# Four of 32 masks of a head moved from VectorE to ScalarE as a steep leaky line

**Trace summary.** How to read it: one execution, slowest core, us unless ns; L and a number is a source line. 1 busy time by engine, 2 the same in 40 slices (tenths; PEclk the granted TensorE clock), 3 DMA queues, 4 the chain that set the end, 5 groups by cost and what they waited for, 6 DMA issues and landing times.

```text
span 3160.4 us, 56341 instructions
## 1 busy us (share of the span) xinstructions
PE 3085.8 (98%) x16588; PEld 2020.8 (64%) x16588; DVE 2437.1 (77%) x8690; ACT 1809.5 (57%) x4758; POOL 1102.9 (35%) x2712
## 2 busy tenths in 40 slices
PE   8999999999999999999999999999999999999998
PEld 8867656655666566656666666656655666676666
DVE  4678778877887788777877787778877887787776
ACT  4465565556555655556555655565556565655554
POOL 2234324433443334334433343334333433342331
PEclk9999999999999999999999999999999999999999
DMA  9110000011011101100001000100111001111110
GB/s 222 33 25 18 22 20 19 19 23 20 19 19 23 20 19 19 23 20 14 15 18 26 18 19 19 25 19 19 19 22 20 19 19 21 27 17 26 19 25 18
DMA packets 92763, 81.25 MB, mean 26 GB/s; under 512 B 56542, under 2 KB 87977, under 8 KB 92457
## 3 DMA queue, kind: packets, MB, share of 16 engines
q1 hardware_dynamic: 91505, 77.26, 11.9%
q10 hardware_dynamic: 952, 0.37, 0.1%
HBM read 38.77 MB, written 1.47 MB: 13 GB/s over the span
## 4 chain that ended last, share of the span: by engine, by line
PE 80%; DVE 8%; ACT 5%; issue 4%; POOL 3%; ACTq 0%; DMA 0%; POOLq 0%
PE ps L687 45%; PE ps L675 16%; DVE wts L1042 5%; ACT wts L858 3%; PE ps L716 2%; PE ps L649 2%; PE ps L700 2%; PE ps L603 2%; PE ps L585 2%; PE ps L634 2%; PE ps L658 2%; PE ps L594 1%; PE ps L705 1%; DVE top L1026 1%; PE ps L625 1%
## 5 line engine op out<-in xcount | busy, mean ns | idle before, releaser
L687 PE MATMUL ps<-wts,table 128*128 128x455 f32 (+1 forms) x5120 | 2200.5, 512 | 0.0
L1042 DVE SCALAR_TENSOR_TENSOR wts<-ps,wts 128x455 f32<-128x455 f32 (+1 forms) x2560 | 1473.6, 579 | 537.9 <-ACT wts L858 526.1
L675 PE MATMUL ps<-st,spread 128*128 128x456 f32 (+1 forms) x2560 | 1372.5, 536 | 51.8 <-DVE wts L1042 45.9
L858 ACT ACTIVATE wts<-ps 128x455 f32<-128x455 f32 (+1 forms) x2560 | 1219.3, 513 | 86.5 <-PE ps L675 83.4
L687 PEld LDWEIGHTS ps<-wts,table 128*128 128x128 f32 x5120 | 940.9, 190 | 190.1 <-issue 127.1
L675 PEld LDWEIGHTS ps<-st,spread 128*128 128x128 f32 x2560 | 483.5, 189 | 457.7 <-DVE wts L1042 326.9
L443 POOL TENSOR_SCALAR stat<-top 114x1 f32<-114x1 f32 (+1 forms) x296 | 79.4, 268 | 1317.1 <-DVE top L1026 1317.1
L829 ACT ACTIVATE sc<-ps 114x128 f32<-114x128 f32 (+1 forms) x296 | 82.2, 278 | 349.0 <-PE ps L649 349.0
L833 ACT ACTIVATE cand_e<-top,stat 114x16 f32<-114x16 f32 (+1 forms) x296 | 90.9, 307 | 311.5 <-POOL stat L450 311.2
L848 ACT ACTIVATE st<-ps 128x228 fp32r<-128x228 f32 (+1 forms) x296 | 106.6, 360 | 280.6 <-PE ps L658 280.6
L459 POOL TENSOR_TENSOR parts<-sc,parts 114x128 f32<-114x128 f32 (+1 forms) x296 | 135.3, 457 | 83.3 <-ACT parts L840 74.7
(11 more groups left out here) (141 smaller groups left out, 3449.8 us busy)
## 6 DMA issues: line engine op xcount, KB each, us to landing
st<-st SPq DMA_DIRECT2D x320, 114.0 KB, 3.8
table<-in_table SPq DMA_DIRECT2D x128, 128.0 KB, 5.2
rz_row<-rz_dram SPq DMA_DIRECT2D x56, 228.0 KB, 4.2
rz_row<-rz_dram SPq DMA_DIRECT2D x24, 165.0 KB, 4.2
scratch<-in_x SPq DMA_DIRECT2D x7, 343.0 KB, 4.1
rz_dram<-rz SPq DMA_DIRECT2D x56, 1.8 KB
out<-s SPq DMA_DIRECT2D x7, 113.8 KB
scratch<-in_x SPq DMA_DIRECT2D x3, 245.0 KB, 3.6
```

What stands on the lines that cost most here:

```text
L675: mm(ps[0:128, g % NA, 0:t], spread[:, q * 128:(q + 1) * 128], st[:, k % 2, ORDER[c // QUADS], 0:t], start=True, stop=True).then_inc(a_rea ...
L687: mm(ps[0:128, ACC + k % 2, 0:t], table[:, k % H, i, :], wts[:, g % RING, 0:t], start=(c == 0), stop=(c == CH - 1)).then_inc(out_done, 1)
L858: A(wts[:, g % RING, 0:t], ps[0:128, g % NA, 0:t], ACT.Exp).then_inc(e_ready, 1)
L1042: V.scalar_tensor_tensor(out=wts[:, g % RING, 0:t], in0=ps[0:128, g % NA, 0:t], scalar=0.0, in1=wts[:, g % RING, 0:t], op0=ALU.is_ge, op1= ...
```

**Old kernel.**

- median of 3 runs: 3162.47 us (3162.01 to 3162.71)
- the profiled execution: 3162.24 us, its span 3160.4 us
- granted TensorE clock: 0.998
- busy: TensorE, its weight loader, VectorE, ScalarE, GpSimd: 98%, 64%, 77%, 57%, 35%
- units start: at 134.6 us, the last row matmuls at 3147 us

**Reference program.**

```
sim = einsum('pbnhd,pkhd->pbnhk', q, pk_keys)        # two sides, 64 scores each
scores, idx = top_k(sim, 16)                         # per side
score = scores[0][..., :, None] + scores[1][..., None, :]
final_scores, pk_idx = top_k(score, 16)              # 16 best pairs of 4096
final_scores = softmax(final_scores)
k = einsum('bnhk,bnhkd->bnhd', final_scores, keys_table[ind])
v = einsum('bnhk,bnhkd->bnhd', final_scores, values_table[ind])
attn = softmax(where(causal, einsum('bihd,bjhd->bhij', q, k), neg))
out = einsum('bhij,bjhd->bhid', attn, v) @ Wo
```

**Change tried.** Units 4, 9, 14 and 20 of every head are no longer masked by VectorE. ScalarE first writes a leaky line of the score into `wts` (the score itself where it is at least zero, 1e30 times the score where it is below), waits for its own result, and then takes the exponential in place; of the very negative values the exponential is zero. The counts of semaphores are split: TensorE waits for the first instruction before it uses the unit's bank again (`steep_ready`), and for the second before the row matmuls (`cut_ready`). The other 28 units stay as they were.

```diff
+ON_ACT = (4, 9, 14, 20)
+STEEP = 1.0e30
+def on_act(g):
+    return g % CH in ON_ACT
+def act_units(g):
+    return g // CH * len(ON_ACT) + sum(1 for c in ON_ACT if c < g % CH)
+def dve_units(g):
+    return g - act_units(g)
...
             def spread_scores(g):
-                if g >= NA:
-                    pe.wait_ge(w_ready, g - NA + 1)
+                if g >= NA and on_act(g - NA):
+                    pe.wait_ge(steep_ready, act_units(g - NA + 1))
+                elif g >= NA:
+                    pe.wait_ge(w_ready, dve_units(g - NA + 1))
...
             def add_rows(g):
-                pe.wait_ge(w_ready, g + 1)
+                if on_act(g):
+                    pe.wait_ge(cut_ready, act_units(g + 1))
+                else:
+                    pe.wait_ge(w_ready, dve_units(g + 1))
...
             def exp_unit(g):
-                A(wts[:, g % RING, 0:t], ps[0:128, g % NA, 0:t], ACT.Exp).then_inc(e_ready, 1)
+                if on_act(g):
+                    A(wts[:, g % RING, 0:t], ps[0:128, g % NA, 0:t], ACT.Prelu, alpha=STEEP).then_inc(steep_ready, 1)
+                    act.wait_ge(steep_ready, act_units(g + 1))
+                    A(wts[:, g % RING, 0:t], wts[:, g % RING, 0:t], ACT.Exp).then_inc(cut_ready, 1)
+                else:
+                    A(wts[:, g % RING, 0:t], ps[0:128, g % NA, 0:t], ACT.Exp).then_inc(e_ready, 1)
...
             def mask_unit(g):
-                dve.wait_ge(e_ready, g + 1)
+                dve.wait_ge(e_ready, dve_units(g + 1))
...
-                if 0 <= g < UNITS:
+                if 0 <= g < UNITS and not on_act(g):
                     mask_unit(g)
```

More of the change, by code:

```diff
@@ L191, in build @@
             sem("a_ready"), sem("e_ready"), sem("w_ready"), sem("out_done"), sem("kv_ready"))
+        steep_ready, cut_ready = sem("steep_ready"), sem("cut_ready")
         xh_ready, h_moved = sem("xh_ready"), sem("h_moved")
```

**After the run.** Run time went down by 0.53%.

The changed kernel took 3146.05 us (median of 5 runs, 3144.65 to 3146.51) beside 3162.66 us for the kernel before (5 runs taken with it), a ratio of 0.9947 with a 95% interval of 0.9936 to 0.9958: 16.6 us faster. The forecast was 3148.3 us. The profiled execution has a span of 3144.0 us, 16.4 us shorter.

The account below looks back on a forecast made before the run. TensorE was taken as the bound, with tenths lost behind VectorE-GpSimd-ScalarE chains. Gains of 6.0 + 6.7 + 2.1 less 0.9 made 13.9 us, so 3148.3 us from 3162.2; the eight-in-ten range was 3126 to 3164.

Parts of the forecast that it names:

- TensorE is the bound and loses tenths at fixed slots: Whole kernel: TensorE, busy 98%, streams at its rate for most of a head, losing a few tenths at fixed slots.
- Unit 4, chain to units 7 to 9: Last pass: without mask 4, MAX8, threshold, `cand_e` and exponential 7 come 0.40 us earlier; gained whole in 7 heads.
- hidden anyway: Rival: what a head gains at unit 8 it waits for later; 3156 to 3168 us, chance 0.18.
- Half of that in the other five-image heads: Sixteen heads gain 0.20 us each, since the next pass's work occupies TensorE while the chain runs; ends 0 and 0.40.
- Unit 20: Seven-image passes: MAX8 0.55 us or more earlier, unit 23 gains 0.32 us in 21 heads, 6.7 us in all.
- Units 9 and 14: Unit 9 shortens VectorE's queue at slot 10, 0.1 us in three heads per seven-image pass, 2.1 us; unit 14 brings 0.
- The loss behind slots 8 to 12 stays: Largest loss of a five-image head: its chain starts later, from TensorE's transposes, and mask 12 is not moved; no gain.
- Unit 21 of the last pass loses 0.13 us: Unit 20's longer ScalarE work makes unit 21's row matmuls 0.13 us late; 0.9 us lost over 7 heads.
- Cost of the two activations: Prelu 544 and 438 ns, like the exponential; each moved unit holds ScalarE 0.51 or 0.61 us longer, 186 us in all.
- Two table loads per unit: Rival: Prelu is not in the exponential's table, 2.57 us more per moved unit; 3480 us or above, chance 0.06.
- ScalarE becomes late: Rival: next masks come some 0.4 us later; 3168 or 3189 us if units 20 and 9 cost in all heads, chance 0.08.
- The signs named: Among others: `cand_e` waits 0.4 us or more less in slots 6 and 22, not in 14 and 30; no extra table loads.

Follow-up runs that it names:

- the MAX8 first: Kernel before, all masks on VectorE, last MAX8 of the top-k chain issued ahead of the mask in slots 4, 12, 20 and 28: 3128.5 us, ratio 0.9895.
- the pair with unit 15: Kernel before with unit 15 alone moved to ScalarE: 3152.26 us; the same with its bank held until the second activation: 3160.02 us (before: 3162.87 us).
- the third activation: The change plus a copy in place between leaky line and exponential in each moved unit: 3184.93 us, ratio 1.0072 to the kernel before.
- the three choices of four moved masks: Masks moved to ScalarE, against the kernel before: 4, 9, 14, 20: 3146.05 us; 5, 10, 15, 21: 3147.6 us; 4, 12, 20, 28: 3122.93 us.

**Why the prediction was right, step by step.**

- **TensorE is the bound and loses tenths at fixed slots**: shown. The third to sixth heads of a seven-image pass did not move by more than 0.03 us with unit 4, unit 20, or units 9 and 14 moved alone.
- **Unit 4, chain to units 7 to 9**: shown, by unit 4 alone, 0.42 us a head over the seven heads that the forecast of 0.40 was for. With the MAX8 first and mask 4 left on VectorE the same units gain nearly as much (76, 99 and 176 ns at 7 to 9, a mean over the last pass, beside 76, 100 and 189). In the change unit 10 gains as well, and a fifth of the gain (95 of 487 ns) is given back at unit 12. That giving back was a rival (hidden anyway), at a fifth of its size: mask 12 hangs on the copy behind L677, which does not move by as much.
- **Half of that in the other five-image heads**: the size was right, by luck. With unit 4 alone these sixteen heads gain 3.0 us beside 3.2, but no kind of head gains half of the chain. The first and eighth heads gain 0.32 to 0.41 us by the chain (units 7 to 9), the second and seventh nothing. The third to sixth gain 0.2 us at unit 5, whose mask stood in VectorE's queue behind mask 4. In these middle heads the reason that I named holds, to its full extent: in head 66 before, ten matmuls of the next pass (L603, from 2741.44) lie between the row matmuls of units 6 and 7, units 8 and 9 follow after 0.69 us, and the chain has nothing to give. In the change unit 9 and unit 20 add to this, 4.4 us in all.
- **Unit 20**: right in sum, in part by luck. The chain is shown for the seventh and eighth heads: 300 and 264 ns at unit 23, the same with the MAX8 first, where I had 0.32 us. In head 30 the MAX8 moved by 0.92 us against the copy and not by 0.55, since no mask and no exponential stand ahead of it now. In the second head the gain lies at the moved unit itself and the next one (0.54 us), and not in the chain: the MAX8 first does not give it (unit 20 loses 169 ns there and unit 21 gains them back). I had named VectorE's queue beside the chain for these heads, but took the price from the chain. In head 17 before, mask 20 stood 0.64 us in that queue after its exponential had ended (797.03 to 797.67). The early bank may have a part in it; no run separates the two there. The prediction said that the bank comes free earlier and counted nothing for it; the pair with unit 15 shows what that is worth at a late place: those heads gain 0.30 us with the early bank and 0.06 with the late one.
- **Units 9 and 14**: 0.06 to 0.13 us at unit 15 in three heads a pass, forecast 0.1, and by the way named, the queue on VectorE. In head 30, with the two alone, mask 12 starts 0.04 us after its exponential ends and not 0.18, the MAX8 behind it starts 0.14 us earlier against unit 12's row matmuls, and unit 15 follows unit 14 after 1.23 us and not 1.37. It is unit 9 that does this, for mask 14 stands behind that MAX8. The same kernel gains 216 ns at unit 9 of the last pass, which I had not counted.
- **The loss behind slots 8 to 12 stays**: right for this change, but the reason was half wrong. I held the MAX8 there to be late from L658 on, and mask 12 ahead of it a part of that; with the MAX8 first, or mask 12 moved, unit 15 gains up to 0.5 us of the 1.0 that it loses. Mask 12 was in its way as mask 4 was in the other's.
- **Unit 21 of the last pass loses 0.13 us**: shown, 0.23 us lost at unit 21 less 0.12 gained at unit 20, 0.11 net, a mean over its eight heads. The trace after shows the step: the moved unit's two activations (3010.82 and 3011.29), the next exponentials from 3011.67, mask 21 at 3012.12, row matmuls of units 20 and 21.

```profile
3010.82 0.44 ACT L884 ACTIVATE wts<-ps 128x325 f32<-128x325 f32 x1
...
3011.29 0.47 ACT L886 ACTIVATE wts<-wts 128x325 f32<-128x325 f32 x1
...
3011.67 1.09 ACT L888 ACTIVATE wts<-ps 128x325 f32<-128x325 f32 x3
...
3011.93 0.71 PE L711 MATMUL ps<-wts,table 128*128 128x325 f32 x2
...
3012.12 0.50 DVE L1072 SCALAR_TENSOR_TENSOR wts<-ps,wts 128x325 f32<-128x325 f32 x1 [1.27 <-ACT wts L888]
...
3012.93 0.71 PE L711 MATMUL ps<-wts,table 128*128 128x325 f32 x2
```

- **Cost of the two activations**: 546 and 441 ns for the leaky line, 583 and 476 for the exponential in place, as taken; 0.03 us between them (3010.82 + 0.44 to 3011.29). ScalarE's busy time rose by 161 us beside the 186 for which I had it held; 10 us of the difference are the waits for its own result, the rest is not explained.
- **Two table loads per unit**: fallen, 27 loads as before. The Trainium skill, "ScalarE: Activation LUTs", section "Table sets: the hidden batching unit", has cheap functions in every set; for this one the 27 loads agree.
- **ScalarE becomes late**: at unit 21 of five-image heads, where unit 20 makes up for it outside the last pass; the seventh heads of the first and ninth pass are slower as a whole, by 0.14 and 0.23 us, at units 12, 15 and 21. In the seven-image passes no head is slower, but the third activation shows that it was near in three heads of most seven-image passes.
- **The signs named**: `cand_e` waits 0.40 us less in slot 6 and hardly at all in slot 22, as forecast. In slot 14 it was not to wait less, but in head 75 it waits 1.20 us where it had waited 1.72. Nothing is gained by that: unit 14's second activation (3003.80 to 3004.28) fills the time, and unit 15 still follows after 1.69 us.

That 16.6 us were measured beside 13.9 forecast is no single term; all three groups of heads gave a little more. Of the 16.2 us found in the distances some 5.3 (7 x 0.54 at units 20 and 21 of the second heads, 8 x 0.2 at unit 5 of the middle five-image heads) came by VectorE's queue or the bank and not by the two chains that the sum was made of. So the mechanism of the prediction carried at most two thirds of the gain, and that the sum came so near is in part luck.

Left open: why the first and eighth heads of seven-image passes lose at units 10 and 12 with the third activation, and how the gain of the second heads divides between queue and bank.

**What to carry to other kernels.**

Look for an instruction that waits on another engine, and read what stands behind it in the same stream: moving the waiting one a slot later gave 38.6 us here, more than twice what the change gave, and as much as the best of the three choices of four moved masks (39.7). When work is moved off an engine that is not the bound, its sum (185 us here) says little; ask of each moved piece what stood directly behind it. And count a resource that comes free earlier, such as a bank after the first of two steps, as a gain of its own where that place is late (0.24 us a head at unit 15).

**What was not expected of the hardware.**

The leaky line with a slope of 1e30 costs no more than the exponential (546 beside 543 ns for 128 x 455), and 320 of them brought no table load among exponentials. The order on one engine alone, with the same instructions, was worth 32.5 us of 3161 on VectorE and 38.6 us of 3163 on ScalarE.
